# The first normalisation of a graph convolution: GpSimd takes two of its fourteen pieces

**Profile.** The page is one execution under the profiler, slowest core; times in us unless marked ns, Lnnn a source line. Parts: engine busy times, 40 slices in busy tenths (PEclk is TensorE's granted clock), DMA queues, the critical chain, the costliest instruction groups (busy, mean ns, idle before and its releaser), DMA issues. The chain is left out here.

```text
span 3316.5 us, 73864 instructions
## 1 busy us (share of the span) xinstructions
PE 2195.5 (66%) x11487; PEld 1595.7 (48%) x11488; DVE 2100.4 (63%) x5467; ACT 1389.3 (42%) x4724; POOL 2391.2 (72%) x2419
## 2 busy tenths in 40 slices
PE   6466377776656467767696666676666677666667
PEld 2355255555455345555443444454444456444446
DVE  8999967766589967776694444464444454444446
ACT  2366389998666479988681000021000014000004
POOL 7877767777777767777665777775777773777773
PEclk9789789999899789998797777787777798777788
DMA  5488734443588745443694333443333332333332
GB/s 166 122 224 223 221 110 140 140 130 104 167 233 233 206 132 163 140 133 105 158 284 161 109 109 109 124 125 107 109 109 109 108 105 79 110 109 109 109 107 80
DMA packets 346750, 466.10 MB, mean 141 GB/s; under 512 B 111879, under 2 KB 262248, under 8 KB 343184
## 3 DMA queue, kind: packets, MB, share of 16 engines
q0 software_dynamic: 111952, 284.59, 29.4%
q1 hardware_dynamic: 161584, 111.23, 11.4%
q10 hardware_dynamic: 72852, 67.08, 7.5%
HBM read 385.50 MB, written 76.97 MB: 139 GB/s over the span
## 5 line engine op out<-in xcount | busy, mean ns | idle before, releaser
L399 PE MATMUL t_ps<-t_ring,shared 128*128 x2640 | 904.1, 495 | 496.9 <-ACTq L236 414.0
L399 PEld LDWEIGHTS t_ps<-t_ring,shared 128*128 128x128 f32 x2640 | 599.3, 244 | 792.4 <-issue 703.2
L185 POOL DMA_INDIRECT ring<-feat_d,srcC x784 | 771.6, 984 | 262.1 <-issue 218.9
L185 POOL DMA_INDIRECT t_ring<-feat_d,srcC x758 | 720.4, 950 | 287.3 <-issue 213.7
L264 ACT ACTIVATE ring<-ring,exC 128x64 f32<-128x64 f32 x3136 | 788.0, 336 | 0.0
L399 PE MATMUL bank<-ring,arena 128*128 x1408 | 429.7, 431 | 166.9 <-ACT ring L264 119.6
L317 DVE TENSOR_TENSOR acc<-acc,t_ps 128x256 f32 x440 | 185.4, 421 | 504.6 <-PE t_ps L399 502.2
L606 POOL DMA_INDIRECT attr_d<-abuf,attr_pos x392 | 405.6, 1035 | 117.6 <-issue 117.6
L185 POOL DMA_INDIRECT t_ring<-rel_d,relC x379 | 360.7, 952 | 161.0 <-issue 108.7
L301 DVE TENSOR_SCALAR shared<-lane,dlocT,weightT 128x128 f32<-128x128 f32 x1320 | 407.0, 359 | 50.8 <-issue 30.2
L1811 ACT COPY t_ring<-t_pt 128x512 f32<-128x512 f32 (+1 forms) x14 | 7.8, 554 | 883.8 <-PE t_pt L1778 883.8
(11 more groups left out here) (295 smaller groups left out, 2689.7 us busy)
## 6 DMA issues: line engine op xcount, KB each, us to landing
arena<-lo_d ACTq DMA_DIRECT2D x392, 128.0 KB
rel_d<-mid_stage SPq DMA_DIRECT2D x25, 1024.0 KB, 4.8
arena<-attr_d SPq DMA_DIRECT2D x98, 260.0 KB, 2.9
abuf<-in_attr SPq DMA_DIRECT2D x56, 448.0 KB
t_ring<-feat_d SPq DMA_DIRECT2D x1536, 1.0 KB
t_ring<-feat_d ACTq DMA_DIRECT2D x1536, 1.0 KB
ring<-feat_d,srcC POOLq DMA_INDIRECT x784
t_ring<-rel_d SPq DMA_DIRECT2D x768, 1.0 KB
```

Of the source, the lines that this page charges most:

```text
L185: pool.indirect_dma_start(out=ring[:, u % RING, j, 0:D], out_offset=None, in_=table, in_offset=bass.IndirectOffsetOnAxis(ap=index[:, u, j: ...
L399: last = pe.matmul(ps[k % len(ps)][:, 0:g.width], hot[:, k % NHOT, j, :], ring[:, slot, j, 0:g.width], start=(j == 0), stop=(j == 1))
```

**Starting point.**

- time, median of 3 runs: 3320.64 us
- profiled execution: its own time, its span: 3318.25 us, 3316.5 us
- busy, share of the span: PE, DVE, ACT, POOL: 66%, 63%, 42%, 72%
- `act_norm`, L1833 (both normalisations, both convolutions): 56 pieces, median 799 ns from start to end
- `dve_stats`, L1846 (both convolutions): 28 statistics, median 694 ns

**Reference program.**

```python
def _hconv(x, src, dst, ew, w1, b1, w2, b2, g, b):
    h = jax.nn.relu(x @ w1 + b1)
    msg = ew[:, None] * h[src]
    agg = jax.ops.segment_sum(msg, dst, num_segments=x.shape[0])
    h = agg @ w2 + b2
    return jax.nn.relu(_bn(h, g, b))
...
h = _hconv(x, src, dst, hyperedge_weight, c1_w1, ...)
h = jax.nn.relu(_bn(h, bn1_g, bn1_b))
h = _hconv(h, src, dst, hyperedge_weight, c2_w1, ...)
h = _bn(h, bn2_g, bn2_b)
return jax.nn.relu(h + residual)
```

**Modification.** GpSimd makes pieces (3, 1) and (5, 1), the second half of the fourth and of the sixth chunk, in two passes each: scale and offset, then the maximum with zero. ScalarE leaves them out of the first normalisation, and VectorE waits on a semaphore of their own for these two. The clearing of `acc` moves from the head of the second round of GpSimd's loop to the first round, behind its gathers and ahead of its pieces.

```diff
+        POOL_PIECES = [(3, 1), (5, 1)]
...
@@ -1827,9 +1828,19 @@
                     evict(q - 1)
             evict(NQ - 1)
 
+        def pool_norm(pool, z):
+            pool.wait_ge(s_coef[z], 2)
+            for r, c in POOL_PIECES:
+                piece = G[r][:, c, 0:(CH[r][1] - CH[r][0]) * P]
+                pool.tensor_scalar(piece, piece, bsc[:, c, 0:1], bsc[:, c, 1:2], ALU.mult, ALU.add)
+                pool.drain()
+                pool.tensor_scalar(piece, piece, 0.0, None, ALU.max).then_inc(s_np[z], 1)
+
         def act_norm(act, z, q, r, signal, func):
             a0, a1 = CH[r]
             for c in range(KD):
+                if q == 0 and (r, c) in POOL_PIECES:
+                    continue
                 act.activation(G[r][:, c, 0:(a1 - a0) * P], G[r][:, c, 0:(a1 - a0) * P], func, bias=bsc[:, c, 1:2],
                                scale=bsc[:, c, 0:1]).then_inc(signal, 1)
 
@@ -1840,9 +1851,12 @@
             act.activation(bsc[:, :, 0], bsc[:, :, 0], ACT.Exp, scale=-0.5).then_inc(s_sqrt[z], 1)
             act.wait_ge(s_coef[z], 2 * q + 2)
 
-        def dve_stats(dve, signal, r):
+        def dve_stats(dve, z, r):
             for c in range(KD):
-                dve.wait_ge(signal, KD * r + c + 1)
+                if (r, c) in POOL_PIECES:
+                    dve.wait_ge(s_np[z], POOL_PIECES.index((r, c)) + 1)
+                else:
+                    dve.wait_ge(s_n1[z], KD * r + c + 1 - len([x for x in POOL_PIECES if x < (r, c)]))
                 dve.bn_stats(bn[:, c, r, :], G[r][:, c, 0:WIDTHS[r]])
 
         def dve_stats_pair(dve, z, q):
@@ -1876,7 +1890,7 @@
                 dve_convolve_late(dve, z, s)
             dve_coefs(dve, z, 0)
             for r in range(NR):
-                dve_stats(dve, s_n1[z], r)
+                dve_stats(dve, z, r)
             dve_coefs(dve, z, 1)
 
         def act_odd(act, n):
@@ -1922,12 +1936,13 @@
             def _(pool):
                 gather_pairs(pool, g_rel, rel_d, relC, ring)
                 for z in range(2):
-                    if z:
-                        pool.wait_ge(s_at[0], NQ)
-                        pool.memset(acc[:, :, 0:D], 0.0).then_inc(s_zero, 1)
                     for k in range(5):
                         pool.wait_ge(stored[k], 16 * 5 * (z + 1))
                     gather_pairs(pool, g_conv[z], feat_d, srcC, ring)
+                    if z == 0:
+                        pool.wait_ge(s_at[0], NQ)
+                        pool.memset(acc[:, :, 0:D], 0.0).then_inc(s_zero, 1)
+                    pool_norm(pool, z)
                 for n in range(1, NT, 2):
                     pool.wait_ge(s_rect, n // 2 + 1)
                     pool.tensor_tensor(X[:, n, :], X[:, n, :], tmp[:, n % 6, :], ALU.add).then_inc(s_outp, 1)
```

More of the change, by code:

```diff
@@ L1674, in tail @@
         stored = [sem(f"t_stored{k}") for k in range(5)]
-        s_at, s_ata, s_atd, s_p, s_g, s_coef, s_sqrt, s_n1, s_n2 = (
+        s_at, s_ata, s_atd, s_p, s_g, s_coef, s_sqrt, s_n1, s_np, s_n2 = (
             [sem(f"t_{tag}_{x}") for tag in convs]
-            for x in ("turned", "even_copied", "odd_copied", "convolved", "evicted", "coefs", "sqrt", "normed",
+            for x in ("turned", "even_copied", "odd_copied", "convolved", "evicted", "coefs", "sqrt", "normed", "normed_pool",
                       "normed_again"))
```

**Predicted.** VectorE's gapless statistics were taken to bound the stretches between coefficients. From 3320.64 us, minus 0.1 won, plus 0.3 for overlap with GpSimd's passes, it predicted 3320.8 us, range 3317.8 to 3324.0 us.

**Effect.** Run time went up by 0.52%.

The changed kernel takes 3339.13 us (median of 8 runs, 3335.98 to 3342.4), the kernel before 3321.88 us beside it (8 runs). The ratio is 1.0052, with a 95% interval of 1.0041 to 1.0063: slower by about 17 us, where no change was forecast. The execution that was profiled took 3341.52 us, with a span of 3339.8 us against 3316.5 us before.

The account below looks back on a forecast made before the run.

Parts of the forecast that it names:

- two passes at up to 3.2 us: GpSimd's work on a borrowed piece: up to 1.6 us per pass over 512 columns, two passes 3.2 us.
- ready near 2753.5 and 2756.7 us: GpSimd's two borrowed pieces, first convolution: both in time for VectorE, which wants them at about 2755.99 and 2758.77 us.
- VectorE works without a gap, and it sets the end: Between coefficients: VectorE's fourteen statistics fill 8.75 us without a gap; VectorE, not ScalarE, sets the end.
- 0.07 us per convolution: Most that relieving ScalarE can win: VectorE has 8.75 us of work for 8.82 us; 0.14 us over both convolutions.
- Moving the clearing up: GpSimd's clearing already ends at 2749.90 us, before the coefficients, so moving it up in the order moves nothing.
- the overlap of GpSimd's passes with the statistics: Four passes at 0.3 us each would cost VectorE 1.2 us per convolution, 2.4 us in all; a fraction expected.
- The rival named as the strongest: Each GpSimd pass shuts VectorE out for its whole length, 12.8 us in all: 3333.4 us; no chance of its own.
- the side that was given 0.04: Whole kernel slower by over 0.2%, chance 0.04; within 0.2% had 0.94, faster by over 0.2% had 0.02.

**Why the prediction was wrong.**

It forecast no change, 3320.8 us in a range of 3317.8 to 3324.0 us; the kernel took 3339.13 us against 3321.88 us.

**The main cause, missed altogether: the maximum pass on GpSimd makes GpSimd's indirect DMAs slower in other stages, about 12 of the 17 us.** The prediction costed GpSimd's passes by when their pieces are ready and by what they do to VectorE. What they do to GpSimd's own DMAs it put at nothing, without a reason. But scatters and gathers make up most of GpSimd's work, and in long stages they follow each other at a fixed distance. In the trace after, they start 1275 ns apart in the scatters (1266 before), 1261 ns in the attention layers' gathers (1254) and 1264 ns in the second convolution's (1254): 392 x 9 + 784 x 7 + 379 x 10 ns are about 12.8 us. With the drain replaced by a wait on the first pass's own semaphore the stretches from coefficients to coefficients became 1.2 us shorter than before the change, and yet the kernel was slower by a ratio of 1.0032 (1.0022 to 1.0043), 10.6 us. Together these are the 12 us, give or take 3.5. When in that kernel the second pass repeated the scale instead of taking the maximum, the gathers of all stages went back to 1251 ns and the ratio to 0.9989 (0.9979 to 0.9999). The maximum against a column of zeros (1.0034) and together with an addition (1.0032) kept the loss. With the maximum behind the first convolution's gathers alone the ratio was 1.0023 and the same stages were slow; behind the second's alone, with the drain, it was 1.0013 and no gather was slow, though the maximum ran just as often.

What this is inside GpSimd stays open. The stages slowed include two that run before the first maximum pass, and the kernels that scale twice and that take the maximum differ in nothing but the second pass's operation and operands, far behind those stages. That fits a state that the maximum leaves, that the gathers behind it settle into, and that lasts into the next execution until the change of phase near 1620 us, where gathers return to 1254 ns. The simpler form, in which any maximum slows whatever comes next, does not fit: with the maximum behind the second convolution's gathers alone, the early stages were not slow. It was not shown directly that one execution hands a state to the next, and the maximum was only run behind a scale pass on the same piece.

**The second cause, about 5 us: a drain was costed at nothing, and took 6.8 and 6.0 us.** The prediction took two passes at up to 3.2 us and had the borrowed pieces ready near 2753.5 and 2756.7 us, well in time. It passed over the drain between them. GpSimd stood still for 6.79 us between the passes in the first convolution and 6.05 us in the second, the pieces came late, VectorE waited 3.40 and 2.65 us, and the two stretches grew by 2.9 and 2.2 us. The second drain of each pair left a gap of only 0.17 us. With a wait on the first pass's own semaphore in place of the drain the gap shrank to 0.09 us and the stretches took 10.86 us, less than the 11.48 us of before. The Trainium skill (GPSIMD Engine Reference, Instruction dispatch) gives about 6 us for the first call of a freshly loaded GpSimd routine, which looks much like this hole. By that rule the hole would have stayed with the wait; it didn't, so here it was the drain. The trace before has the price, had it been read: at the end of the first phase GpSimd's last gather ends near 1609.7 us and its next work, a clearing, starts at 1619.62 us after 9.98 us of idle time, and the drain between them lasts until 1617.2 us, 7.6 us beyond the last gather; the end of the kernel has another, 8.1 us long and 45 us behind the start of the last gather.

```profile
1608.70 0.95 POOL L185 DMA_INDIRECT ring<-feat_d,srcC  x1 [0.30 <-issue]
1619.62 1.80 POOL L1392 MEMSET mid_blocks<- 128x2048 f32 x1 [9.98 <-POOLq L109]
```

**"VectorE works without a gap, and it sets the end": wrong, though small.** The prediction read 695 ns per statistic as VectorE's own speed, so that relieving ScalarE could win 0.07 us per convolution. But the statistics started 0.705 us apart before, which is the distance of ScalarE's pieces. With two pieces on GpSimd and no drain, the statistics behind the first borrowed piece started 0.593 us apart, each recorded at about 0.676 us, so that their records overlap; fourteen took 8.12 us instead of 8.75, and each stretch became 0.6 us shorter. Without the drain the borrowing wins 1.2 us in these stretches, and ScalarE set the pace before.

**What held.** Moving the clearing up is free: with GpSimd's list empty the ratio was 0.9998. So is the overlap of GpSimd's passes with the statistics, whose price had been put at a fraction of 2.4 us: beside the passes a statistic took 694 to 695 ns as before. In the changed kernel one maximum pass (2772.65 us, for 1.49 us) fell among statistics that no longer waited for ScalarE, and they started 0.59 to 0.61 us apart, as they did with no pass beside them. The rival named as the strongest, that each pass shuts VectorE out for its length (3333.4 us), is false here, though its number lay nearer to the result than the forecast. The Trainium skill (SBUF — State Buffer, SBUF: two separate sides) has GpSimd and VectorE lock each other out only for VectorE operations that read two operands in SBUF or run in a two-port mode. A statistic reads one operand, and the trace agrees: 694 ns beside a pass. In the tail of the kernel before, VectorE's addition with two operands took 0.69 us beside GpSimd's additions and 0.41 us without them.

**The range.** It was built from the spread of the runs and held no term for what an engine's new work does to the engine's old work. The time that did come lay on the side that was given 0.04.

**What to carry to other kernels.**

Before an idle engine that also issues indirect DMAs is given arithmetic, price two things that no busy share shows: what stands between its instructions (the first drain behind gathers cost 6 to 7.4 us, a semaphore wait 0.09 us), and whether its DMAs keep their pace afterwards. A step of 7 to 10 ns in 1250 ns is invisible in one row, and over 1555 indirect DMAs it was ten times what the change could win; compare the median distance between the starts of the commonest instruction in every stage, those ahead of the change too. And a row in which an engine is busy without a gap doesn't show that this engine sets the pace: the statistics recorded at 0.695 us each could start 0.593 us apart once their pieces lay ready. Compare the distance of their starts with that of the producer's.

**What the runs showed of the hardware that was not expected.**

- A GpSimd pass over 128 x 512 with multiply and add takes 0.77 us, with a maximum 1.49 us (number in the instruction), 1.56 us (column) or 1.93 us (maximum and addition). Multiply and add are two operations as well, so it is the maximum that makes a pass long, and not the count alone.
- The first drain behind a long run of gathers holds GpSimd for 6.0 to 7.4 us beyond the pass before it (three cases), even when the last gather was issued more than 15 us earlier; the next drain only 0.17 us. The drain at the end of the kernel is 8.1 us long where none came between it and the last gather, and 0.83 us where one did. That wins no time: from the last coefficients to the end it took 25.7 to 26.3 us with the long one and 25.9 to 26.0 us with the short one.
- With a maximum (here behind a scale pass) ahead of the second convolution's gathers these start 10 to 11 ns later each, and stages that run before it in the same program are slow too, by 7 and 9 ns; with it behind the last gathers alone (one kernel, with the drain) no stage was slow. Multiply and add in the same places slows none.
